# Cross attention: which key tiles TensorE turns and which a DMA turns, and when a head's loads are issued

### What does this kernel compute?

```python
def _L0_xattn_ref(x, cond, Wq, bq, Wkv, bkv, Wp, bp):
    ...
    q = _fq_sym(q, axis=-1)
    k = _fq_sym(k, axis=-1)
    v = _fq_sym(v, axis=2)
    attn = jnp.einsum('bhqd,bhkd->bhqk', q, k)
    attn = jax.nn.softmax(attn.astype(jnp.float32), axis=-1)
    attn = _fq_unsigned(attn, axis=-1)
    out = jnp.einsum('bhqk,bhkd->bhqd', attn, v)
    out = jnp.transpose(out, (0, 2, 1, 3)).reshape(B, N, C)
    return out @ Wp + bp
```

### What was edited?

- TensorE now turns tiles 0 to 23 (24 tiles, groups 0, 1 and 2), one step after their exponentials, in slots 0, 2 and 5 of a step (before: tiles 24 to 46 in slots 1, 3 and 5). All three evictions are on ScalarE: two after the first exponential of a step and one after the second. VectorE has none.
- One DMA turns tiles 24 to 46 (23 tiles). It waits for the second exponential of its step, where that of before waited for the first.
- The loads of the next head are cut into 13 pieces and issued behind the transpositions of steps 0 to 9. The weights for the stage behind are issued in the last head's steps, cut into 13 DMAs, and not at the start of the stage.
- VectorE copies the scores unscaled (times 1.0) and takes the maximum; the scale goes into the exponential, as a value per partition. GpSimd needs five operations in place of three for a bias.
- The values are prepared in 8 pieces from step 6 on, before in 10 from step 4 on.

```diff
...
-        NB = 6
+        EDGES = (0, 8, 16, 24, 32, 40, 47)
+        NB = len(EDGES) - 1
         TB = 8
         PAD = TILES * P
-        FLOWN = (0,)
-        TURNED = ((3, "act"), (4, "dve"), (5, "act"))
-        NT = len(TURNED)
+        FLIGHTS = ((24, 47),)
+        TURN_AT = ((0, 1), (2, 1), (5, 1))
+        EVAC_AT = ((0, 1), (0, 1), (1, 1))
+        NT = len(TURN_AT)
         LN255 = float(np.log(255.0))
-        VB = 5
-        VFIRST = 4
+        VB = 6
+        VFIRST = 6
...
-        low = sb("low", [P, 2, SG])
+        high = sb("high", [P, 2, SG // 2])
+        shift, bias = sb("shift", [P, 2]), sb("bias", [P, 2])
...
+        VCUTS = (0, 12, 24, 36, TILES)
+        ND = 9
+        PIECES = len(VCUTS) - 1 + ND
+        LOADS = ((0,), (1,), (2,), (3,), (10, 11, 12), (4, 5), (6,), (7,), (8,), (9,))
...
+            def fly(n, flight, par):
+
+                sp.wait_ge(s["exp"], NEXP * n + part_of(carried(flight)[-1]) + 1)
                 sp.sem_inc(s["held_sp"], 1)
                 if not never(n, 2):
-                    sp.wait_ge(s["pv"], NB * (n - 2) + groups(part)[-1] + 1)
+                    sp.wait_ge(s["pv"], NB * (n - 2) + carried(flight)[-1] + 1)
                 sp.sem_inc(s["held_sp"], 1)
-                lo, hi = CUTS[part], CUTS[part + 1]
-                sp.dma_start_transpose(et[:, par, lo:hi, :], e[:, par, lo * P:hi * P]).then_inc(s_fly[par][part], 16)
+                lo, hi = FLIGHTS[flight]
+                sp.dma_start_transpose(et[:, par, lo:hi, :], e[:, par, lo * P:hi * P]).then_inc(s_fly[par][flight], 16)
+
+            def values_in(h, lo, hi):
+
+                if lo == 0:
+                    later(sp, s["vr"], VPARTS * h)
+                    sp.sem_inc(s["held_sp"], 1)
+                full = min(hi, TILES - 1)
+                sp.dma_start(vf[:, lo * HD:full * HD].rearrange("p (j d) -> p j d", d=HD),
+                             v_dram[lo * P:full * P, :].rearrange("(j p) d -> p j d", p=P)[:, :, ds(h * HD, HD)])\
+                  .then_inc(s["vf"], 16)
+                if hi == TILES:
+                    sp.dma_start(vf[0:REST, full * HD:hi * HD], v_dram[full * P:KEYS, ds(h * HD, HD)]).then_inc(s["vf"], 16)
+
+            def keys_in(h, hp, part, half):
+
+                if part == 0 and half == 0:
+                    later(sp, s["qk"], SG * RT * (h - 1))
+                    sp.sem_inc(s["held_sp"], 1)
+                at = slice(half * KEYS // 2, (half + 1) * KEYS // 2)
+                sp.dma_start(kT[part * HD:(part + 1) * HD, hp, at], kT_dram[part, ds(h * HD, HD), at]).then_inc(s_kq[hp], 16)
+
+            def queries_in(h, hp, part):
+
+                sp.dma_start(qs[part * HD:(part + 1) * HD, hp, :], qT_dram[ds(h * HD, HD), :]).then_inc(s_kq[hp], 16)
+
+            def load(h, hp, piece):
+
+                if piece < len(VCUTS) - 1:
+                    values_in(h, VCUTS[piece], VCUTS[piece + 1])
+                elif piece < len(VCUTS) + 5:
+                    keys_in(h, hp, (piece - len(VCUTS) + 1) // 2, (piece - len(VCUTS) + 1) % 2)
+                else:
+                    queries_in(h, hp, piece - len(VCUTS) - 5)
 
             def step(n, t, hp, k, n2):
-                if t == 1 and not last_head(hp, k):
-                    load(2 * k + hp + 1, 1 - hp)
-                for part in FLOWN:
-                    fly(n, part, t % 2, n2)
+                for flight in range(len(FLIGHTS)):
+                    fly(n, flight, t % 2)
+                if t < len(LOADS) and not last_head(hp, k):
+                    for piece in LOADS[t]:
+                        load(2 * k + hp + 1, 1 - hp, piece)
+                if t < len(ahead[1]) and last_head(hp, k):
+                    out, src = ahead[1][t]
+                    sp.dma_start(out, src).then_inc(ahead[2], 16)
 
             sp.wait_ge(s["pad"], 2)
-            load(0, 0)
-            fetch(sp, ahead)
+            for piece in range(PIECES):
+                load(0, 0, (piece + len(VCUTS) - 1) % PIECES)
...
-            LINKS = (SG - 2) // 2 + (SG - 2) % 2
-
-            def lowest(n, par):
+            LINKS = SG // 2 + 1
+
+            def highest(n, par):
 
                 if not never(n, 2):
                     pool.wait_ge(s["exp"], NEXP * (n - 2) + 1)
-                src, at, done = top[:, par, 0:1], 1, 0
-                while at < SG:
-                    two = at + 1 < SG - 1
-                    end = at + 1 == SG
-                    pool.wait_ge(s["copy"], SG * n + at + (2 if two else 1))
-                    if done:
-                        pool.wait_ge(s["top"], LINKS * n + done)
                     pool.sem_inc(s["held_pool"], 1)
-                    if end:
-                        pool.tensor_scalar(low[:, par, 0:1], src, top[:, par, at:at + 1], LN255, ALU.min, ALU.add)\
-                            .then_inc(s["bias"], 1)
-                    elif two:
-                        pool.tensor_scalar(low[:, par, at:at + 1], src, top[:, par, at:at + 1], top[:, par, at + 1:at + 2],
-                                           ALU.min, ALU.min).then_inc(s["top"], 1)
+                for i in range(SG // 2):
+                    last = 2 * i + 2 >= SG
+                    pool.wait_ge(s["copy"], SG * n + (SG if last else 2 * i + 3))
+                    if i > 0:
+                        pool.wait_ge(s["top"], LINKS * n + i)
+                    pool.sem_inc(s["held_pool"], 1)
+                    at = 2 * i + 1
+                    src = top[:, par, 0:1] if i == 0 else high[:, par, i - 1:i]
+                    if last:
+                        pool.tensor_scalar(high[:, par, i:i + 1], src, top[:, par, at:at + 1], None, ALU.max)\
+                            .then_inc(s["top"], 1)
                     else:
-                        pool.tensor_scalar(low[:, par, at:at + 1], src, top[:, par, at:at + 1], None, ALU.min)\
-                            .then_inc(s["top"], 1)
-                    src = low[:, par, at:at + 1]
-                    done += 0 if end else 1
-                    at += 2 if two else 1
-                assert done == LINKS, (done, LINKS)
+                        pool.tensor_scalar(high[:, par, i:i + 1], src, top[:, par, at:at + 1], top[:, par, at + 1:at + 2],
+                                           ALU.max, ALU.max).then_inc(s["top"], 1)
+                pool.wait_ge(s["top"], LINKS * n + SG // 2)
+                pool.tensor_tensor(shift[:, par:par + 1], high[:, par, SG // 2 - 1:SG // 2], nsq[:, ds(n, 1)], ALU.mult)\
+                    .then_inc(s["top"], 1)
+                pool.wait_ge(s["top"], LINKS * n + LINKS)
+                pool.sem_inc(s["held_pool"], 1)
+                pool.tensor_scalar(bias[:, par:par + 1], shift[:, par:par + 1], LN255, None, ALU.add)\
+                    .then_inc(s["bias"], 1)
...
-                at = turned(i)
-                before = (n, TURNED[at - 2][0]) if at >= 2 else (n - 1, TURNED[at - 2 + NT][0])
-                if not never(before[0], 0):
-                    pe.wait_ge(*evacs(*before))
+                if not never(n, (1 - i) // NT + 1):
+                    pe.wait_ge(s["eva"], NT * n + i - 1)
                 for j in group(i):
-                    ins = pe.transpose(ps_t[:, bank(par, i), (j - i * TB) * P:(j - i * TB + 1) * P],
-                                       e[:, par, j * P:(j + 1) * P].bitcast(BF16), identb[:])
+                    at = (j - EDGES[i]) * P
+                    ins = pe.transpose(ps_t[:, bank(par, i), at:at + P], e[:, par, j * P:(j + 1) * P].bitcast(BF16), identb[:])
                 ins.then_inc(s["T"], 1)
 
             def attend(n, i, t, par, hp, k, n2):
 
-                if part_of(i) in FLOWN:
-                    if i == groups(part_of(i))[0]:
-                        pe.wait_ge(s_fly[par][part_of(i)], 16 * (n2 + 1))
-                else:
-                    pe.wait_ge(*evacs(n, i))
+                if i < NT:
+                    pe.wait_ge(s["eva"], NT * n + i + 1)
+                for flight in range(len(FLIGHTS)):
+                    if i == carried(flight)[0]:
+                        pe.wait_ge(s_fly[par][flight], 16 * (n2 + 1))
...
-                    for i in range(g * NT // SG, (g + 1) * NT // SG):
-                        if not never(n, 1):
-                            turn(n - 1, TURNED[i][0], 1 - par)
+                    for i, (slot, lag) in enumerate(TURN_AT):
+                        if slot == g and not never(n, lag):
+                            turn(n - lag, i, (par + lag) % 2)
...
-                        if part in FLOWN:
-                            act.wait_ge(s_fly[par][part], 16 * n2)
-                        else:
-                            act.wait_ge(s["T"], NT * (n - 2) + turned(groups(part)[-1]) + 1)
+                        if part == 0:
+                            act.wait_ge(s["T"], NT * (n - 2) + NT)
+                        for flight in range(len(FLIGHTS)):
+                            if part_of(carried(flight)[0]) == part:
```

(95 more changed lines are left out.)

### What does the profiler show before the change?

How to read it: one execution, slowest core, us unless ns; L and a number is a source line. 1 busy time by engine, 2 the same in 40 slices (tenths; PEclk the granted TensorE clock), 3 DMA queues, 4 the chain that set the end, 5 groups by cost and what they waited for, 6 DMA issues and landing times. The chain is left out here.

```text
span 3241.0 us, 72951 instructions
## 1 busy us (share of the span) xinstructions
PE 2573.9 (79%) x24489; PEld 1479.7 (46%) x24496; DVE 2671.3 (82%) x5732; ACT 2148.0 (66%) x2956; POOL 548.4 (17%) x1098
## 2 busy tenths in 40 slices
PE   5999997999995677777777777777777777776997
PEld 2333333444442445444444444444444454543675
DVE  5888887666665899989989999999999999977433
ACT  5777771133332788778878877887787787873532
POOL 0000000022222322212222222222221222110000
PEclk9999996999997899999989999999999899988899
DMA  5000001134446676676567567577666657552001
GB/s 173 2 2 1 2 2 46 37 105 112 112 112 144 117 125 115 109 123 116 107 122 125 100 116 126 97 122 122 113 111 122 120 99 126 100 124 79 1 0 46
DMA packets 874198, 294.42 MB, mean 91 GB/s; under 512 B 836602, under 2 KB 850666, under 8 KB 872452
## 3 DMA queue, kind: packets, MB, share of 16 engines
q1 hardware_dynamic: 873988, 291.94, 45.6%
HBM read 75.03 MB, written 39.90 MB: 35 GB/s over the span
## 5 line engine op out<-in xcount | busy, mean ns | idle before, releaser
L1248 DVE TENSOR_SCALAR_CACHE_REDUCE p_sc<-p_ps_s,p_nsq 128x1000 f32<-128x1000 f32 x1344 | 1605.4, 1254 | 127.8 <-PE p_ps_s L1124 127.6
L1224 ACT ACTIVATE p_e<-p_sc,p_low 128x3072 uint16<-128x3072 f32 x448 | 1249.6, 2789 | 325.9 <-POOL p_low L1089 262.9
L1124 PE MATMUL p_ps_s<-p_kT,p_qs 96*128 96x500 bf16 x2688 | 852.4, 401 | 417.6 <-DVE p_sc L1248 332.9
L1149 PEld LDWEIGHTS p_ps_o<-p_vh,p_et 128*128 128x128 f16 (+1 forms) x10528 | 471.4, 98 | 403.3 <-issue 124.9
L1149 PE MATMUL p_ps_o<-p_vh,p_et 128*128 128x32 f16 (+1 forms) x10528 | 476.6, 178 | 64.1 <-DMA p_et<-p_e 64.1
L1124 PEld LDWEIGHTS p_ps_s<-p_kT,p_qs 96*128 (+1 forms) x2688 | 161.6, 99 | 579.5 <-DVE p_sc L1248 446.2
L1136 PE MATMUL p_ps_t<-identb,p_e 128*128 128x128 bf16 x5152 | 418.7, 226 | 3.9 <-ACT p_e L1224 1.7
L1136 PEld LDWEIGHTS p_ps_t<-identb,p_e 128*128 128x128 bf16 x5152 | 313.7, 101 | 5.9 <-issue 3.2
L1208 ACT ACTIVATE p_et<-p_ps_t 128x512 int32<-128x512 int32 x448 | 249.7, 557 | 70.7 <-PE p_ps_t L1136 70.7
L489 PE MATMUL p_ps_u<-p_pair,p_w 128*64 128x448 f32 x896 | 215.7, 581 | 21.7 <-DVE p_pair L320 18.2
L320 DVE TENSOR_SCALAR p_pair<-p_hn,p_hb 128x112 f32<-128x112 f32 x1120 | 218.1, 271 | 5.2 <-issue 2.9
(11 more groups left out here) (179 smaller groups left out, 2797.7 us busy)
## 6 DMA issues: line engine op xcount, KB each, us to landing
k_parts_T<-p_kTs SPq DMA_DIRECT2D x96, 187.5 KB, 5.9
p_kT<-k_parts_T SPq DMA_DIRECT2D x48, 375.0 KB, 5.4
p_ctxT<-in_ctxT SPq DMA_DIRECT2D x24, 500.0 KB, 4.1
v_rows<-p_vf SPq DMA_DIRECT2D x48, 250.0 KB
p_vf<-v_rows SPq DMA_DIRECT2D x16, 736.0 KB, 10.4
p_qs<-q_ints_T SPq DMA_DIRECT2D x48, 112.0 KB, 6.3
p_xa<-in_x SPq DMA_DIRECT2D x4, 896.0 KB, 10.7
p_y<-in_x SPq DMA_DIRECT2D x1, 3584.0 KB, 13.1
```

Source lines behind the costliest of these rows:

```text
L1124: ins = pe.matmul(ps_s[:, g % 2, b, 0:MW], qs[:, hp, ds(t * P, P)], kT[:, hp, g * GW + b * MW:g * GW + (b + 1) * MW], start=True, stop=True)
L1149: ins = pe.matmul(ps_o[:, hp, ds(t * HD, HD)], et[0:rows, par, j, :].bitcast(FP16), vh[0:rows, hp, j * HD:(j + 1) * HD], start=(j == 0), s ...
L1224: act.activation(e[:, par, lo:hi], sc[:, par, lo:hi], ACT.Exp, bias=low[:, par, 0:1], scale=-1.0, accum_out=sums[:, hp, t * NEXP + part:t ...
L1248: dve.tensor_scalar(sc[:, par, g * GW:(g + 1) * GW].rearrange("p (b n) -> p b n", b=GB), ps_s[:, g % 2, :, 0:MW], nsq[:, ds(n, 1)], None, ...
```

### How long did it take before?

| | us |
|---|---|
| time, median of 3 (lowest, highest) | 3245.45 (3244.84, 3246.34) |
| the profiled execution's own time | 3242.87 |
| its span in the profile | 3241.0 |
| PE busy (weight loads apart) | 2573.9 (79%) |
| DVE busy | 2671.3 (82%) |
| ACT busy | 2148.0 (66%) |
| POOL busy | 548.4 (17%) |
| mean granted TensorE clock | 0.933 of full |

### Faster or slower?

The kernel now needs 6.5% less time.

| | before | after |
|---|---|---|
| time, median (lowest, highest), us | 3245.14 (3243.11, 3246.34) | 3033.27 (3032.96, 3035.49) |
| ratio, 95% interval | | 0.9349 [0.9333, 0.9365] |
| profiled span, us | 3241.0 | 3031.2 |
| DVE busy | 82% | 82% |
| ACT busy | 66% | 75% |

The change saves 212 us. Forecast were 3035 us, in a range of 3005 to 3095.

What follows compares the result with a forecast made beforehand. VectorE limited before, with a stall of 5 to 7 us a head; after, VectorE and ScalarE equally. 224 steps at 7.3 instead of 8.28 us save 220, giving 3025; some 10 back makes 3035 us, range 3005 to 3095.

Steps and rivals of the forecast that it cites:

- The sum: Cross attention: 224 steps at 7.3 instead of 8.28 us save 220, giving 3025; some 10 put back, so 3035 us.
- 7.3 us a step: Cross attention: forecast step length after the change, over 224 steps, with the stall of a head nearly vanished.
- the forecast difference of 0.98 us: Cross attention, each of 224 steps: 7.3 us in place of the measured 8.28, saving 220 us.
- some 10 for small stalls and the drain: Cross attention: a few small stalls and a longer drain at the end, last half by DMA, put back some 10 us.
- ScalarE's 7.25: ScalarE, each step after the change: two exponentials of 2.79 us and three evictions of 0.56 us make 7.25 us.
- 7.08 us of copies: VectorE, each step after the change: copies take 7.08 us once the eviction is gone, plus about 0.12 for the normalisation.
- equally full: VectorE and ScalarE after the change: 7.08 us plus about 0.12 a step against 7.25, so neither engine has more room.
- its 7.76: VectorE, undisturbed step before the change: six copies at 1.18 us and an eviction of 0.69 us make 7.76 us.
- The strongest way to the other side: DMA queue: load pieces on ten steps a head each delay the late transposition 1.7 us, adding 272; about 3300; slower 0.04.

### Why was the prediction right?

**The main cause** is that one PSUM eviction left the engine that set the pace. VectorE needed 7.78 us a step before (six copies at 1.18, an eviction of 0.60 and 0.10 for the normalisation), and the new limit, ScalarE with its third eviction, needs 7.18 us. That is 0.60 us on 224 steps, 134 us of the 212. With only the tiles and the evictions changed, and loads and scale as they were, the kernel took 3121 us, 127 us less than before. With one of the three evictions moved back from ScalarE to VectorE the full change took 3084 us, 51 us more; VectorE then needs 7.42 us a step (six copies at 1.12, the eviction and the normalisation) against ScalarE's 7.18, and the difference on 224 steps is 54 us.

**The second cause** is the stall of a head, when 13 us of load issues stood in the queue ahead of a transposition. With the loads alone cut up and moved behind, the kernel before gained 71 us, and with them alone put back in one block the changed kernel lost 99, some 9 of them before the first exponential. Beyond its 14 undisturbed steps a head had 7.1 us, and now has 1.6, which is some 82 us on the 15 heads that load for a next one. (Of the 7.1 us some 2.3 were not this stall, but a gap in every second head that no edit of the loads removed; see what is left.) In 1160 us of the kernel after nobody waited for the transposing DMA; before it was 46 us in 10 waits. The Trainium skill, DMA: Bandwidth & Descriptors, section "Queues, rings and completion order", says that on each DMA engine the descriptors of a queue are consumed in ring order. The order that the trace shows lies before that, in the issue: SyncE issues one DMA behind the other, and the transposition at 2000.57 us only starts when the load block of 1987.29 to 2000.17 us is out. The order on the DMA engines themselves no run here shows.

**The sum held.** Forecast were 7.3 us a step, and 159 steps in 1160 us are 7.30. 224 times the forecast difference of 0.98 us gave 220 us, less some 10 for small stalls and the drain; the measured 212 are within 2 us of the forecast. That it came so close is in part luck, since errors cancelled twice. The 7.3 us were ScalarE's 7.25 and hardly anything for stalls; measured are 7.18, which is 16 us less on 224 steps, and 0.12 for the rest of 1.6 us a head. And the 10 us are not what they were named for: the drain is 3 us longer as forecast, but the start of the stage is 6 us earlier, which was not forecast, and against that the first head now takes 108.7 us where the later ones take 102.1, and the last, which loads nothing for a next one, had little stall to lose: from its first exponential to its last it took 104.7 us before, where the others took 109.6 to 113.9.

**One term was mis-sized, without a consequence.** The prediction gave VectorE 7.08 us of copies, which with 0.12 us for the normalisation made both engines "equally full". It took the spacing of 1.18 us from the trace of before and overlooked that the change gives the copy a constant for an operand that was read per partition. The spacing fell to 1.12 us with the scale moved, so VectorE needs only 6.82 us, normalisation included, and ScalarE alone sets the pace. For the kernel before it took the eviction by its duration, 0.69 us, where the starts stand 0.60 apart, and left out 0.10 for the normalisation, so that its 7.76 is right by two errors. The forecast of ScalarE was 7.25 us, from the durations of its instructions; the spacing is 7.18. Since ScalarE was the larger term of the two, the error of VectorE's did not reach the sum.

**The scale's move** shows how such a term is worth nothing or much by what it stands beside. Made alone, with VectorE at the limit, it should have saved 6 x 0.06 x 224 = 81 us, and saved 41, because the rest of a head grew from 7.1 to 10.3 us. Taken out of the full change, where ScalarE is at the limit, it changed 3033 to 3029 us, inside the intervals. Of the 3.2 us a head by which the rest grew when it was made alone, about 1.9 us are longer waits of TensorE for the DMA (6.5 against 4.6 us each), and some 0.4 us a longer gap of VectorE in every second head (5.3 against 4.6 us); why both grew was not found, and the remainder has no cause either.

**The strongest way to the other side** was that each of ten load pieces a head would hold up the late transposition by 1.7 us, 272 us in all. It did not come about. Landing takes 5.4 us as it took 5.5, and the pieces hold the queue for 0.4 to 1.4 us a step, in which the next transposition is not ready yet. That the transposition starts one exponential later was nearly free even with the old loads: with the tiles and evictions alone changed, the rest of a head was 7.6 us against 7.1.

**What is left**: the rest of 1.6 us a head. It falls on every second head from the fourth on, as one gap of some 4 us in which VectorE waits for scores, with TensorE waiting for nothing that the profile shows; the copy behind such a gap in the kernel after:

```profile
1973.87 1.20 DVE L1264 TENSOR_SCALAR_CACHE_REDUCE p_sc<-p_ps_s 128x1000 f32<-128x1000 f32 x1 [3.85 <-PE p_ps_s L1142]
```

the same gap in the kernel before, which has it at the same place of every second head (4.4 to 4.8 us), as every run here has, the shortest with 2.5 us:

```profile
1634.21 1.26 DVE L1248 TENSOR_SCALAR_CACHE_REDUCE p_sc<-p_ps_s,p_nsq 128x1000 f32<-128x1000 f32 x1 [4.60 <-PE p_ps_s L1124]
```

and the waits of TensorE in the kernel after, 1400 to 2700 us:

```profile
PE p_ps_s L1142 <- DVE p_sc L1264: 120.6, 317, 0.8
...
PE p_ps_s L1142 <- issue: 18.7, 7, 3.9
...
PE p_ps_o L1165 <- DMA p_et<-p_e: 2.7, 1, 2.7
```

So this gap is not what the change left of the load stall, but was there beside it before. Two heads are one turn of the program's loop, so the jump back is the suspect; no run tested it. Nor was it tried whether it matters which half of the tiles flies: in the run that saved 127 us the three evictions on ScalarE and the DMA on the second half came together, and the 51 us of the eviction put back are the only part of it measured by itself. Nor were the values' 8 pieces from step 6 on changed by themselves; they came with the loads.

### What carries over to other kernels?

Add up each engine's time per step from the spacing of the starts, and move work only from the fullest engine to one that stays below the new maximum: 0.60 us moved here saved 0.57 a step (127 us on 224 steps), and a further 0.36 taken from the engine that was no longer the fullest saved nothing. Where a queue carries both latency-bound transfers and bulk loads, cut the loads into pieces that fit between two of the former, and issue each piece behind, not ahead: that was worth 71 to 99 us here. Look at what a step's shortening does to the stalls that it used to cover, since half of a gain can go there.

### What did the runs show of the hardware?

- VectorE's copy of 128x1000 f32 out of PSUM with a multiplication and a running extreme is issued every 1.18 us with a multiplier per partition and every 1.12 us with a constant (the maximum in place of the minimum came with the same edit, and the two were not separated). The Trainium skill, VectorE: DVE Perf Modes, section "Scalar operands", names both kinds of operand, a constant and a [P, 1] value read per partition; the two spacings are from the traces here.
- ScalarE's exponential of 128x3072 takes 2.86 us to the start of the next instruction with a constant scale (kernel before, 2024.19 to 2027.05) and 2.95 us with one per partition (the kernel before with only the scale moved, 1697.87 to 1700.82).
- While ScalarE never idles, the recorded duration of the same instruction grows with the spacing unchanged at 7.18 us a step: in the kernel after from 2.95 to 3.35 us over two heads, and it falls back to 2.95 behind the gap that follows (as at 1973 us). The highest is 3.56 us, at the end of the first three heads, between which there is no such gap. Means of such records overstate the cost.
